# The third normalisation on ScalarE, another order of VectorE's work within a slot, and most of the routing one slot earlier

**Profiler page.** How to read it: one execution, slowest core, us unless ns; L and a number is a source line. 1 busy time by engine, 2 the same in 40 slices (tenths; PEclk the granted TensorE clock), 3 DMA queues, 4 the chain that set the end, 5 groups by cost and what they waited for, 6 DMA issues and landing times.

```text
span 1218.9 us, 22822 instructions
## 1 busy us (share of the span) xinstructions
PE 1001.4 (82%) x7576; PEld 575.0 (47%) x7576; DVE 753.5 (62%) x2690; ACT 489.4 (40%) x788; POOL 788.6 (65%) x888
## 2 busy tenths in 40 slices
PE   2468988898889888998899851999988888988696
PEld 1223544354444444444444431666656556665342
DVE  5636777877887788778877642455544343433466
ACT  1245455455555555455555410333323222322007
POOL 3213227657766776677666777777777777777756
PEclk9979999999999999999999965999999988999798
DMA  3568567934443544354334224765645544451595
GB/s 76 146 159 215 164 189 218 225 101 144 144 123 111 147 141 117 116 151 141 106 118 142 82 67 145 220 192 179 181 138 177 169 150 138 136 186 55 204 364 206
DMA packets 220018, 188.40 MB, mean 155 GB/s; under 512 B 19968, under 2 KB 194176, under 8 KB 219904
## 3 DMA queue, kind: packets, MB, share of 16 engines
q1 hardware_dynamic: 120576, 101.11, 28.4%
q10 hardware_dynamic: 76800, 43.59, 12.7%
q0 software_dynamic: 22528, 42.24, 10.4%
HBM read 63.59 MB, written 98.11 MB: 133 GB/s over the span
## 4 chain that ended last, share of the span: by engine, by line
PE 28%; POOL 25%; DVE 20%; issue 17%; DMA 4%; ACT 3%; SPq 1%; ACTq 0%; DVEq 0%; POOLq 0%
POOL y L549 19%; PE O L1208 5%; DVE ATT L640 4%; PE SC L1175 3%; DVE STATS L612 3%; DVE NORM_C L623 3%; PE LB L1285 2%; POOL RSTD L463 2%; DVE NORM_D L623 2%; POOL slots L481 2%; PE LB L1277 2%; PE SC L1337 2%; DMA KS<-KP 2%; PE LA L1277 2%; PE LA L1148 2%
## 5 line engine op out<-in xcount | busy, mean ns | idle before, releaser
L549 POOL DMA_INDIRECT y<-OUTB,IDS x320 | 307.3, 960 | 99.2 <-issue 94.4
L481 POOL DMA_INDIRECT slots<-ROWS,IDX x256 | 251.5, 982 | 77.1 <-issue 76.8
L1208 PE MATMUL O<-ATT,VONE 128*25 128x512 f32 (+3 forms) x2048 | 180.5, 448 | 13.1 <-ACT ATT L997 11.2
L640 DVE SCALAR_TENSOR_TENSOR ATT<-SC,CAUSAL 128x512 f32<-128x512 f32 x256 | 163.5, 679 | 38.0 <-PE SC L1175 35.5
L994 ACT ACTIVATE ATT<-SC 128x1024 f32<-128x1024 f32 x128 | 130.9, 1023 | 112.9 <-PE SC L1175 111.7
L1175 PE MATMUL SC<-QS,KS 64*128 64x128 bf16 (+1 forms) x2048 | 129.4, 238 | 37.6 <-DMA KS<-KP 19.3
L1100 ACT ACTIVATE SH<-SC 128x256 f32<-128x256 f32 (+1 forms) x128 | 62.8, 491 | 206.6 <-PE LA L1338 123.5
L461 POOL TENSOR_TENSOR VE<-MV,EPS 128x4 f32<-128x4 f32 x64 | 13.1, 204 | 199.8 <-DVE MV L617 199.3
L1175 PEld LDWEIGHTS SC<-QS,KS 64*128 64x128 bf16 x2048 | 59.6, 96 | 162.9 <-issue 77.4
L1346 PEld LDWEIGHTS LC<-W,HT 128*128 128x128 f32 x384 | 56.4, 206 | 71.9 <-DVE HT L925 48.1
L925 DVE TENSOR_TENSOR HT<-SH,LB 128x512 f32<-128x512 f32 x64 | 35.3, 552 | 87.6 <-PE LC L1346 63.1
(11 more groups left out here) (222 smaller groups left out, 1856.3 us busy)
## 6 DMA issues: line engine op xcount, KB each, us to landing
LIST<-slots SPq DMA_DIRECT2D x32, 810.0 KB
slots<-FILL ACTq DMA_DIRECT2D x64, 324.0 KB, 4.2
y<-FILL ACTq DMA_DIRECT2D x32, 512.0 KB
QS<-QP SPq DMA_DIRECT2D x96, 128.0 KB
KS<-KP SPq DMA_DIRECT2D x96, 128.0 KB
YA<-y SPq DMA_DIRECT2D x8, 1024.0 KB, 10.8
W<-in_w_dram SPq DMA_DIRECT2D x96, 64.0 KB
slots<-FILL ACTq DMA_DIRECT2D x32, 162.0 KB
```

The source lines that it names most:

```text
L481: pool.indirect_dma_start(out=slots[:, :], out_offset=bass.IndirectOffsetOnAxis(ap=IDX[f.par][:, tile, k:k + 1], axis=0), in_=ROWS[f.par][ ...
L549: pool.indirect_dma_start(out=y4[:, :], out_offset=bass.IndirectOffsetOnAxis(ap=IDS[q][:, tile:tile + 1], axis=0), in_=OUTB[q][:, tile, :] ...
L640: last = nc.vector.scalar_tensor_tensor(out=att_diagonal(hg, side, h), in0=SC[:, 2 * (s % 2) + side, :].rearrange("p (k q) -> p k q", k=TI ...
L1208: last = nc.tensor.matmul(O[32 * i:32 * i + BESIDE + DH + 1, key * P:SEQ], VONE[b.par][:, key, 4 * hg + i, :], att, start=key == 0 and hg ...
```

**Old kernel.**

- median of 3 runs (lowest, highest): 1217.88 us (1217.0, 1252.28)
- the profiled execution: its own time, its span: 1220.69 us, 1218.9 us
- mean granted clock of TensorE over the span: 0.943
- TensorE busy, VectorE, ScalarE, GpSimd over the span: 82%, 62%, 40%, 65%
- TensorE busy in 340 to 500 us (steady part of phase one): 141.15 of 160 us, granted clock 0.99
- VectorE, ScalarE, GpSimd busy in 340 to 500 us: 130.53, 85.96, 110.81 us
- same step of two successive sequences (TensorE transposes of normalisation 0 in the chain): 375.95 and 416.72 us: 40.77 us apart
- first phase, by the busy times of the stretches: to about 730 us

**Reference program.**

```python
out = _layernorm(x, g1, b1)                      # normalisation 0
out = out @ (sf_w * mask).T + sf_b
x = x + out
out = _layernorm(x, g2, b2)                      # normalisation 1
# 16 heads of width 8: scores q k / sqrt(8), then
att = jax.nn.relu(scores) * causal
att = att / (jnp.sum(att, axis=-1, keepdims=True) + 1e-09)
out = (att @ v) @ wo.T + bo
x = x + out
out = _layernorm(x, g3, b3)                      # normalisation 2, the third
out = jax.nn.relu(out @ ff1_w.T + ff1_b)
out = out @ ff2_w.T + ff2_b
x = _layernorm(x_in + x + out)                   # normalisation 3
# mixture of 32 experts: softmax gate, best 4 of 8 groups, best 4 experts in them,
# at most 1280 tokens an expert, gated feed-forward of width 128, sum over experts
x = _layernorm(x + experts(x))
```

**Patch.** The third normalisation was `(x - mean) * rstd` by VectorE at place 33. Now VectorE computes `SHIFT2 = -mean * rstd` (128x4) there, and ScalarE computes `x * rstd + SHIFT2` at place 34 by four activations; TensorE's transposes of the result stay at 35. In each slot VectorE now does `rden` and `ctx` of the context first and `den` last, where all three stood in the middle. The routing steps from `group_four` to `row` move one slot earlier, with `weight_sum` and `row` placed ahead in the slot; `group_four` now shares the slot of `group_top` and waits in it for the maxima.

```diff
@@ -57,8 +57,8 @@
 PE_AT = {"t1": -17, "sf": -15, "t2": -10, "q": -9, "k": -7, "v": 1, "pv": (5, 6, 7, 7), "by_token": 14, "ct": 28, "wo": 29, "t3": 35, "ff1": (36, 37, 38, 39), "ff2": (41, 42, 43, 44), "t4": 52, "logits": 54, "counts": 66}
-ACT_AT = {"n1T": -17, "n2T": -10, "q_out": -9, "k_out": -7, "q_part2": -8, "k_part2": -6, "save": 12, "ctT": 28, "n3T": 35, "h1": (36, 37, 38, 39), "x2T": 52, "exp": 60}
-DVE_AT = {"stats0": -22, "aggr0": -21, "norm0": -18, "x1": -15, "stats1": -14, "aggr1": -13, "norm1": -11, "q_rest": -9, "k_rest": -7, "v_out": 1, "den": 14, "rden": 15, "ctx": 16, "xm": 29, "stats2": 30, "aggr2": 31, "norm2": 33, "xf": 44, "stats3": 45, "aggr3": 46, "norm3": 49, "lg": 54, "group_max": 55, "group_top": 56, "group_four": 57, "group_mark": 58, "group_left": 59, "masked": 60, "top": 61, "top_four": 62, "top_mark": 63, "sel": 64, "weight_sum": 65, "row": 66, "pos": 66, "carry": 67, "slots8": 67, "idx": 68}
+ACT_AT = {"n1T": -17, "n2T": -10, "q_out": -9, "k_out": -7, "q_part2": -8, "k_part2": -6, "save": 12, "ctT": 28, "norm2": 34, "n3T": 35, "h1": (36, 37, 38, 39), "x2T": 52, "exp": 60}
+DVE_AT = {"stats0": -22, "aggr0": -21, "norm0": -18, "x1": -15, "stats1": -14, "aggr1": -13, "norm1": -11, "q_rest": -9, "k_rest": -7, "v_out": 1, "den": 14, "rden": 15, "ctx": 16, "xm": 29, "stats2": 30, "aggr2": 31, "shift2": 33, "xf": 44, "stats3": 45, "aggr3": 46, "norm3": 49, "lg": 54, "group_max": 55, "group_top": 56, "group_four": 56, "group_mark": 57, "group_left": 58, "masked": 59, "top": 60, "top_four": 61, "top_mark": 62, "sel": 63, "weight_sum": 64, "row": 65, "pos": 66, "carry": 67, "slots8": 67, "idx": 68}
 POOL_AT = {"rstd0": -21, "xsf": -20, "rstd1": -12, "x1b": -8, "xfb": -8, "q_less2": -7, "k_less2": -5, "rstd2": 31, "xs": 31, "rstd3": 47, "row": 68, "scatter": (69, 70, 73, 74, 75, 75, 77, 77, 78, 78, 80, 81, 82, 83, 84, 85)}
 PE_LATE = {"counts": {NB - 3: 62, NB - 2: 60}}
 ACT_LATE = {"exp": {NB - 2: 57}}
@@ -202,6 +202,7 @@
         KP = [sb(f"KP{i}", [P, SEQ], BF16) for i in range(3)]
         VONE = pair("VONE", [P, TILES, NH, BESIDE + DH + 1])
         OSB = sb("OSB", [P, SEQ])
+        SHIFT2 = sb("SHIFT2", [P, TILES])
         DEN, RDEN = sb("DEN", [P, TILES, 8]), sb("RDEN", [P, TILES, 8])
         CTX, CTXT = sb("CTX", [P, TILES, D]), sb("CTXT", [P, SEQ])
         H1 = sb("H1", [P, FFC, SEQ])
@@ -224,7 +225,7 @@
         tok_next = sem("tok_next")
 
         setup_pool, setup_dve, setup_act = sem("setup_pool"), sem("setup_dve"), sem("setup_act")
-        v_zeroed = sem("v_zeroed")
+        v_zeroed, shift2_ready = sem("v_zeroed"), sem("shift2_ready")
         stacks_zeroed, sfw_ready, qk_weights = sem("stacks_zeroed"), sem("sfw_ready"), sem("qk_weights")
 
         dve_slots = sem("dve_slots")
@@ -729,6 +730,15 @@
 
                     after(dve, dve_slots, ticks[0])
                     last, owed = None, False
+                    for step, name in ((1, "rden"), (2, "ctx")):
+                        for pair in range(2):
+                            if q := due(b, s, DVE_AT[name] + 10 * pair):
+                                owed, last = owed or last is not None, context(q, pair, step)
+                    if e := due(b, s, DVE_AT["weight_sum"], dict.fromkeys(DVE_LATE["routing_end"])):
+                        last = sum_weights(e)
+                    if e := due(b, s, DVE_AT["row"], dict.fromkeys(DVE_LATE["routing_end"])):
+                        write_sum(e)
+                        owed, last = owed or last is not None, None
                     if c := due(b, s, DVE_AT["stats0"]):
                         dve.wait_ge(x_in[c.par], 16 * (c.half + 1))
                         last = stats(0, X[c.par])
@@ -749,9 +759,12 @@
                         dve.wait_ge(t1_done, c.n + 1)
                         normalise(1, NORM[1], X1, c).then_inc(n2_ready, 1)
                         owed, last = owed or last is not None, None
-                    if d := due(b, s, DVE_AT["norm2"]):
-                        after(dve, t3_done, d.n)
-                        normalise(2, NORM[2], XM, d).then_inc(n3_ready, 1)
+                    if d := due(b, s, DVE_AT["shift2"]):
+                        dve.wait_ge(rstd_ready[2], d.n + 1)
+                        after(dve, n3_ready, d.n)
+                        nc.vector.scalar_tensor_tensor(out=SHIFT2[:, :], in0=MV[2][:, :, 0], scalar=-1.0,
+                                                       in1=RSTD[2][:, :], op0=ALU.mult, op1=ALU.mult
+                                                       ).then_inc(shift2_ready, 1)
                         owed, last = owed or last is not None, None
                     if c := due(b, s, DVE_AT["q_rest"]):
                         dve.wait_ge(q01_ready, c.n + 1)
@@ -780,10 +793,6 @@
                                     [P, TILES, 4, DH]), ALU.add)
                         added.then_inc(v_ready, 1)
                         owed, last = owed or last is not None, None
-                    for step, name in enumerate(("den", "rden", "ctx")):
-                        for pair in range(2):
-                            if q := due(b, s, DVE_AT[name] + 10 * pair):
-                                owed, last = owed or last is not None, context(q, pair, step)
                     if d := due(b, s, DVE_AT["xm"]):
                         dve.wait_ge(wo_done, d.n + 1)
                         dve.wait_ge(x_used, d.n + 1)
@@ -821,11 +830,14 @@
                         last = nc.vector.tensor_reduce(RMAX[:, :], LG[:, :, :], AX, ALU.max)
                     if e := due(b, s, DVE_AT["group_top"]):
                         for t in range(TILES):
-                            nc.vector.max(GM8[:, t, :], GM[:, t, :])
+                            last_max = nc.vector.max(GM8[:, t, :], GM[:, t, :])
+                        last_max.then_inc(dve_slots, 1)
+                        ticks[0] += 1
                         after(dve, ex_ready, e.n)
                         nc.vector.tensor_scalar(NRMAX[:, :], RMAX[:, :], -1.0, None, ALU.mult).then_inc(nrmax_ready, 1)
                         owed, last = True, None
                     if e := due(b, s, DVE_AT["group_four"]):
+                        after(dve, dve_slots, ticks[0])
                         last = nc.vector.memset(GM8[:, :, TOPG:8], OUT_OF_REACH)
                     if e := due(b, s, DVE_AT["group_mark"]):
                         for t in range(TILES):
@@ -848,11 +860,6 @@
                             last = nc.vector.match_replace(MR[:, t, :], M8[:, t, :], ML[:, t, :], OUT_OF_REACH)
                     if e := due(b, s, DVE_AT["sel"], dict.fromkeys(DVE_LATE["routing_end"])):
                         last = select(e)
-                    if e := due(b, s, DVE_AT["weight_sum"], dict.fromkeys(DVE_LATE["routing_end"])):
-                        last = sum_weights(e)
-                    if e := due(b, s, DVE_AT["row"], dict.fromkeys(DVE_LATE["routing_end"])):
-                        write_sum(e)
-                        owed, last = owed or last is not None, None
                     if f := due(b, s, DVE_AT["pos"], dict.fromkeys(DVE_LATE["routing_end"])):
                         last = positions(f)
                     if f := due(b, s, DVE_AT["carry"], dict.fromkeys(DVE_LATE["routing_end"])):
@@ -863,6 +870,9 @@
                     if f := due(b, s, DVE_AT["idx"], dict.fromkeys(DVE_LATE["routing_end"])):
                         indices(f)
                         owed, last = owed or last is not None, None
+                    for pair in range(2):
+                        if q := due(b, s, DVE_AT["den"] + 10 * pair):
+                            owed, last = owed or last is not None, context(q, pair, 0)
                     for n, place in DVE_LATE["routing_end"].items():
                         if SLOTS * (b.n - n) + s == place:
                             routing_end(b.shift(n - b.n), last)
@@ -1056,6 +1066,13 @@
                         act.wait_ge(ct_done, d.n + 1)
                         after(act, wo_done, d.n)
                         nc.scalar.copy(CTXT[:, :], LB[:, :]).then_inc(ctT_ready, 1)
+                    if d := due(b, s, ACT_AT["norm2"]):
+                        act.wait_ge(shift2_ready, d.n + 1)
+                        after(act, t3_done, d.n)
+                        for t in range(TILES):
+                            last = nc.scalar.activation(NORM[2][:, t, :], XM[:, t, :], ACT.Identity,
+                                                        bias=SHIFT2[:, t:t + 1], scale=RSTD[2][:, t:t + 1])
+                        last.then_inc(n3_ready, 1)
                     if d := due(b, s, ACT_AT["n3T"]):
                         if d.n == 0:
                             act.wait_ge(rest_in, REST_IN)
```

**Outcome.** The edit saved 0.72% of the run time.

| | before | after |
|---|---|---|
| median (16 runs each) | 1217.49 us | 1207.47 us |
| ratio, 95% interval | | 0.9928 (0.991 to 0.9946) |
| the profiled execution: own time, span | 1220.69, 1218.9 us | 1205.17, 1203.4 us |
| mean granted clock of TensorE in it | 0.943 | 0.941 |
| start of the second phase (first copy of XE by ScalarE) | 762.1 us | 746.5 us |

The ratio leaves out the executions of the kernel before near 1250 us, a slower state in which the granted clock was lower (0.90 to 0.92). "At full clock" means a sequence during which the granted clock was 1.00 throughout. The second phase is counted here from its first copy, later than the border of about 730 us that was read from the busy times.

A forecast was written before the change was run, and what follows sets the result against it. TensorE bounds the first phase, with about 4.8 us idle a sequence, mostly ending on VectorE. Gains of 0.6, 0.4 and 0.2 us make 1.2 us a sequence, 17 us in all: 1201 us, between 1187 and 1216.

The forecast's parts named there:

- 1.2 us a sequence: First phase: 0.6 us at the third normalisation's transposes, 0.4 us at the context products and 0.2 us from earlier masking.
- The stop at the third normalisation: TensorE's 1.43 us stop before the third normalisation's transposes: they start about 0.6 us earlier.
- earlier masking: VectorE, 2 us ahead, also masks earlier, removing part of the waits behind: 0.2 us a sequence.
- VectorE was freed as forecast: With the third normalisation gone from VectorE, KF and the logits copy LG come some 2 us earlier.
- ScalarE became last to arrive: Before the third normalisation's transposes: KF at about 357.5, its cast to 358.9, ScalarE's activations to 360.3.
- ScalarE's four activations: Third normalisation on ScalarE: four 128x128 activations estimated at 0.35 us each, 1.4 us in all, behind KF's cast.
- The context products: TensorE's stops of 0.77 and 1.11 us there: 0.4 us won for both, the first removed by products first.
- the sum of the weights: At the second context stop, only this leaves VectorE's slot: 0.1 to 0.2 us.
- 1.2 us times the sequences is the gain: First phase: 1.2 us times 16 sequences, minus some hidden by fill and drain, gives 17 us.
- The strongest way to the other side: ScalarE's 1.4 us delay its ReLUs, costing 1 us a sequence more than won: 1234 us; slower given 0.05.

**Why the prediction was right, and where its terms were off.**

Forecast were 1201 us, 1187 to 1216, most likely within 2%. Measured were 1207.47 us and a ratio of 0.9928. The side, the range and the place were right; the forecast gain of 17 us was about twice the 9 us measured.

**The main cause.** A sequence of the first phase takes 39.50 us instead of 40.77 at full clock, 1.27 us less. TensorE's stops in front of work that VectorE had to deliver shrank: the 0.77 us before the context transposes is gone and the 1.43 us before the transposes of the third normalisation is 1.02, together 1.18 us of the 1.27. With one part at a time, the interval fell by 0.67 us for the routing one slot earlier, by 0.37 us for the normalisation by ScalarE and by 0.15 us for the order within the slot: 1.19 us together, so the parts nearly add up. The prediction's 1.2 us a sequence was right as a sum. That is partly luck: one of its two places was put too high and the other too low, and the errors cancel.

**The stop at the third normalisation: right in kind, too large.** The prediction had 0.6 us from it and 0.2 from earlier masking; alone the move gave 0.37. VectorE was freed as forecast (KF, its step for K that stood behind the normalisation, no longer waits for it), and ScalarE became last to arrive as forecast. The mis-sized step is ScalarE's four activations, put at 0.35 us each by interpolation from one of 32 columns and one of 512; they took 0.478 us each and, as the next starts before one has ended, 1.65 us in all instead of 1.4. These 0.25 us are about what lies between 0.6 and the measured 0.37. The interpolation was between unlike rows: the one of 32 columns has one operand with a value for each partition (the bias), the new ones have two, and that of 512 columns reads PSUM; which of this counts, no run isolates. The Trainium skill states in ScalarE: Activation LUTs, section What ACT_TABLE_LOAD costs, that an activation takes 186 ns, 0.833 ns a column and some 93 ns for each of scale and bias that is a per-partition operand; for 128 columns that is an estimate of 479 ns, and the trace's 478 ns agrees. The remaining 0.2 us of earlier masking did not appear: with the normalisation moved alone, the waits for the masking stayed at 4.4 us in four sequences.

**The context products: the wrong part was credited, and too little.** The prediction counted 0.4 us, said that putting the products first removes the first stop, and that only the sum of the weights, 0.1 to 0.2 us, leaves the slot. With the order alone the first stop did go, and the scores' wait behind it grew from 1.1 to 1.8 us: 0.15 us a sequence and no change in time that can be measured. What counted was the routing's move, which the prediction had sized by one instruction of 0.16 us. It also takes the reduction (0.40 us) and the row write (0.28 us) of the weights out of VectorE's unbroken run from the addition X to the masking. From the start of X to that of the masking it was 3.97 us before, 3.38 with the routing moved alone (418.08 to 421.46 us), 3.70 with the order alone, which only puts the reciprocal ahead of X, and 3.18 with the whole change. Alone the routing's move gave 0.67 us a sequence.

**The step that fell short: 1.2 us times the sequences is the gain.** The prediction multiplied by some 14 sequences to get 17 us. Over the 12 to 13 long intervals of the first phase that would be 15 to 17 us, and the first pair of traces even showed it (15.6 us at the start of the second phase). A second pair, both kernels run once more, showed 11.3, the timed runs about 9. What takes part of it back is TensorE's clock, a term that the prediction did not have. In single stretches of 3.4 us the granted clock is 0.50, which is 1.2 GHz, and 1.00, 2.4 GHz, around them; where they lie differs between executions. In the kernel before, those of the steady part lie behind the context products and cost 0.7 to 0.8 us each, since TensorE has a wait soon after that swallows the rest; in the kernel after they lie at the transposes of the third normalisation and cost 1.6 us. The traces of after also have more of them in the first phase (five and six against four and three). In the second pair of traces, from the fifth to the thirteenth interval, they cost 1.5 us before and 5.2 us after: 3.7 of the 5 us by which 11.3 falls short of 16. The same holds for the parts: the routing move alone should by its interval have brought 8 us over 12 intervals and brought 0.6 (ratio 0.9995, 0.9978 to 1.0012), and the normalisation's move alone had nine such stretches and a first phase as long as before. Over the timed runs, (1 - granted clock) times the span averages 67 to 68 us before, 73 to 75 us for the three parts and 71 to 73 us for the whole change. This measure is half of the time spent at half clock, so a stretch of 3.4 us counts 1.7, and the whole change has by this estimate two or three stretches more an execution. What each stretch costs is shown in the traces; that more of them come because the work stands otherwise is what the averages suggest, but no run isolates it.

**What the change removes from VectorE.** The normalisation took 3.91 us there and not the 1.11 us that its four instructions take undisturbed, because three of the four were held up, each beside one of GpSimd's three additions on other data. With the additions made to wait until it had finished, and nothing moved to ScalarE, the median instruction took 342 ns instead of 1203. The Trainium skill describes this in SBUF — State Buffer, section Who interferes with whom: VectorE and GpSimd share a pair of SBUF ports, and when VectorE runs in a mode that uses both of its pairs, which a tensor_scalar like the normalisation can enter, whichever of the two starts first blocks the other for its whole instruction; the trace agrees. In that run the kernel took 1227.7 us (ratio 1.0081): GpSimd's 1.4 us of waiting delayed the DMAs that stack Q and K, and the scores waited up to 2.8 us for them.

**The strongest way to the other side**, ScalarE's new work pushing back its ReLUs, did not come: TensorE's wait for the ReLU in front of the context products was 2.4 us in four sequences before and after.

**What to carry to other kernels.**

In a schedule of many steps in program order, a wait that is removed can reappear one wait later, as 2.7 of 3.1 us did here: find the unbroken run of work on the engine that is waited for, and take work out of that run. Here, taking work out gave 0.67 us a sequence and a new order within it 0.15. What a stretch of reduced clock costs depends on the slack behind the place where it falls (0.7 to 0.8 us here in front of a wait, 1.6 us where none followed). So read the interval at full clock to judge the schedule and the timed runs to judge the time, and do not take a single pair of traces for the gain. An engine whose instructions take three times as long as the same ones elsewhere, as here 1203 ns for 342, may be blocked and not overloaded; moving the blocked work and delaying the blocker are two different changes, and the second here lengthened the chain of DMAs behind the blocker.

**What the runs showed of the hardware.**

- VectorE's new instruction on 128x4 elements, `SHIFT2`, took 1.07 us in all 16 sequences (1059 to 1129 ns). Both its inputs lie in SBUF, and GpSimd's addition XS runs beside it (347.15 to 348.40 us). So a small instruction does not escape such a block. The negation of the maxima, also 128x4, had a median of 1251 ns before and 154 ns after: before it stood beside GpSimd's subtraction of K (363.33 and 363.38 us), after it starts at 352.38 us, ahead of that subtraction at 354.67.
- The masking, with one input in PSUM, took 0.68 us per 128x512 in the median of every kernel (653 to 694 ns), also beside GpSimd's addition XFB (349.80 and 349.78 us in the trace after).
- A stretch of half clock of 3.4 us followed stops of 0.77 and 1.11 us in one kernel and of 0.61 and 1.02 us in the other, while the same pairs of stops in most other sequences of these two kernels were followed by none. With the normalisation by ScalarE alone, six of the nine steady sequences had one behind the same 0.77 and 1.11 us.
